# Second attention of a two-layer cross-attention block: a ring of seven score banks in units of four and three, and one bank for the sums

**Profile.** One profiled execution on the slowest core, in us unless ns is written; L12 is line 12 of the kernel. 1 busy time (PEld: TensorE's weight loads), 2 busy tenths in 40 slices (PEclk: granted clock), 3 DMA queues, 4 the chain that ended last, 5 costly groups with the idle time before them and its releaser, 6 DMA issues. The chain is left out here.

```text
span 1843.2 us, 22701 instructions
## 1 busy us (share of the span) xinstructions
PE 1566.4 (85%) x8229; PEld 601.5 (33%) x8229; DVE 857.6 (47%) x2331; ACT 1373.5 (75%) x1441; POOL 156.9 (9%) x154
## 2 busy tenths in 40 slices
PE   5689788898988984594789999999999999995896
PEld 3464244554554553543211111111111111112342
DVE  7677999999999998565220000000000000003334
ACT  5736778887887875312279999999999999993432
POOL 3640111111102011010000000000000000000000
PEclk8769899999999997697669999999999999998998
DMA  4340869869679698360000003200310000003200
GB/s 118 119 129 0 159 142 206 180 155 228 149 162 218 152 205 211 87 167 27 5 18 1 1 1 44 33 1 1 50 27 1 1 1 1 1 1 98 92 1 12
DMA packets 70414, 147.59 MB, mean 80 GB/s; under 512 B 22121, under 2 KB 40770, under 8 KB 69370
## 3 DMA queue, kind: packets, MB, share of 16 engines
q0 software_dynamic: 13616, 75.73, 20.6%
q1 hardware_dynamic: 56250, 69.50, 13.9%
q10 hardware_dynamic: 432, 0.85, 0.1%
HBM read 56.82 MB, written 14.02 MB: 38 GB/s over the span
## 5 line engine op out<-in xcount | busy, mean ns | idle before, releaser
L1937 ACT ACTIVATE ex<-ps 128x1536 f32<-128x1536 f32 x536 | 721.9, 1493 | 6.0 <-PE ps L1891 5.9
L1906 PE MATMUL ps<-ex,V 128*9 128x512 f32 x3200 | 419.8, 597 | 0.5 <-ACT ex L1937 0.4
L851 PE MATMUL ps<-K,qst 128*128 128x512 f32 (+1 forms) x832 | 393.6, 604 | 31.3 <-ACT srow L921 22.1
L1891 PE MATMUL ps<-Q,K 52*128 52x512 bf16 (+1 forms) x1632 | 322.7, 385 | 39.1 <-ACT ex L1937 34.2
L1947 DVE COPY o<-ps 9x512 f32<-9x512 f32 x32 | 22.0, 687 | 714.2 <-PE ps L1910 713.5
L1052 DVE MAX8 cand<-srow 128x8 f32<-128x200 f32 (+1 forms) x1024 | 318.3, 358 | 9.0 <-ACT srow L921 8.9
L1012 DVE SCALAR_TENSOR_TENSOR both<-srow,top,both 128x1536 f32<-128x1536 f32 (+1 forms) x128 | 239.3, 1870 | 24.6 <-ACT both L938 24.2
L921 ACT COPY srow<-ps 128x1024 f32<-128x1024 f32 (+1 forms) x224 | 205.0, 924 | 47.4 <-PE ps L851 46.4
L938 ACT ACTIVATE both<-srow,shift 128x1536 f32<-128x1536 f32 (+1 forms) x128 | 209.4, 1638 | 22.5 <-DMA both<-both 20.9
L1891 PEld LDWEIGHTS ps<-Q,K 52*128 52x128 bf16 (+1 forms) x1632 | 60.7, 94 | 448.2 <-ACT ex L1937 433.2
L851 PEld LDWEIGHTS ps<-K,qst 128*128 128x128 f32 x832 | 150.8, 198 | 168.0 <-issue 116.4
(11 more groups left out here) (331 smaller groups left out, 1056.5 us busy)
## 6 DMA issues: line engine op xcount, KB each, us to landing
both<-both POOLq DMA_DIRECT2D x69, 768.0 KB, 8.7
v_ring<-v_rows SPq DMA_DIRECT2D x84, 256.0 KB, 4.6
both<-both POOLq DMA_DIRECT2D x23, 898.0 KB, 13.1
K<-k_parts SPq DMA_DIRECT2D x48, 204.0 KB
k_parts<-kl SPq DMA_DIRECT2D x12, 384.0 KB, 2.7
shares<-share_rows SPq DMA_DIRECT2D x8, 512.0 KB, 9.5
V<-v_rows SPq DMA_DIRECT2D x4, 900.0 KB, 6.5
v_rows<-v1g SPq DMA_DIRECT2D x12, 288.0 KB, 3.7
```

What stands on the lines that cost most here:

```text
L851: last = M.matmul(ps[:, BANK_OF[item] + b, 0:c1 - c0], qst[:, h, :], K0[:, c0:c1], start=True, stop=True)
L1891: last = M.matmul(out, K1[rows_, quad % 2, hh // 2, keys], Q1[rows_, 4 * quad + hh, tb * TB:(tb + 1) * TB], start=True, stop=True, tile_po ...
L1906: last = M.matmul(out, V1[:, quad % 2, g, VW * j:VW * j + VW], ex1[:, slot(w, 4 * g + j), :], start=g == 0, stop=False, tile_position=(0, ...
L1937: C.activation(ex1[:, s:s + NBANK, :], ps[:, b:b + NBANK, :], ACT.Exp)\
```

**Starting point.**

- time, median of three: 1838.1 us (1837.76 to 1845.25)
- span of the profiled execution: 1843.2 us
- exponentials of this stage: first start 942.2 us, last start 1668.6 us, 536 of them
- 1360 to 1460 us, a stretch of the stage: PE busy 95.54 us, ScalarE 99.43 us, VectorE 2.75 us of 100
- granted TensorE clock in that stretch: 1.00 of full speed
- whole span: TensorE, ScalarE, VectorE busy: 85%, 75%, 47%

**Computes.**

```python
def _L1_xattn_ref(x, y, wq, bq, wk, bk, wv, bv, wo, bo):
    B, Sq, E = x.shape                     # 1, 1024, 128; y is 1 x 6404 x 96
    H, D = (16, 8)
    q = (x @ wq + bq).reshape(B, Sq, H, D).transpose(0, 2, 1, 3)
    k = (y @ wk + bk).reshape(B, -1, H, D).transpose(0, 2, 1, 3)
    v = (y @ wv + bv).reshape(B, -1, H, D).transpose(0, 2, 1, 3)
    scores = jnp.einsum('bhqd,bhkd->bhqk', q, k) / jnp.sqrt(D)
    attn = jax.nn.softmax(scores, axis=-1)
    out = jnp.einsum('bhqk,bhkd->bhqd', attn, v)
    return out.transpose(0, 2, 1, 3).reshape(B, Sq, E) @ wo + bo
```

**Modification.** The ring has seven banks, in units of four tiles (banks 0 to 3) and three (banks 4 to 6) in turn. The units run on across the passes: 460 of them for 8 x 201 tiles, the last with one tile. Within a unit the scores alternate between the two halves of the array's rows. The sums of every pass lie in bank 7, which is set to zero once; one copy of all 128 rows empties it after each pass, and the first sums of the next pass wait for that copy. The memset of the output tile on GpSimd is gone, and SBUF holds 14 slots of exponentials where it held 12.

```diff
-        NSLOT, NBANK = 12, 3
+        TOTAL = NPASS * NTILE
+        FOUR, THREE = 4, 3
+        RUN = FOUR + THREE
+        NSLOT = 2 * RUN
+        UNITS, tile = [], 0
+        while tile < TOTAL:
+            size = min(THREE if len(UNITS) % 2 else FOUR, TOTAL - tile)
+            UNITS.append(list(range(tile, tile + size)))
+            tile += size
...
+        LAST_UNIT = [UNIT_OF[tiles_of(*divmod(v, NG))[-1]] for v in range(NSUM)]
+        SUMS_BEHIND = [[v for v in range(NSUM) if LAST_UNIT[v] + 2 == u] for u in range(NU + 2)]
...
-                PL.memset(o1[:, :, :], 0.0).then_inc(S("o1_zero"), 1)
...
+                def scores(u):
+                    if u >= 2:
+                        pe.wait_ge(S("exped1"), u - 1)
+                    spots = [(tile, base_bank(u) + k) for k, tile in enumerate(UNITS[u])]
+                    rows = [[x for x in spots if place(x[0])[2] % 2 == a and place(x[0])[1] < FULL1] for a in range(2)]
+                    left = [x for x in spots if place(x[0])[1] == FULL1]
+                    if len(rows[1]) > len(rows[0]):
+                        rows.reverse()
+                    order = left + [x for pair in itertools.zip_longest(*rows) for x in pair if x is not None]
+                    for tile, b in order:
+                        last = score(tile, b)
+                    last.then_inc(S("scored1"), 1)
...
-                        if w >= 2:
-                            pe.wait_ge(S("o1_read"), 4 * (w - 1))
+                        if w >= 1:
+                            pe.wait_ge(S("o1_read"), w)
+                        else:
+                            pe.wait_ge(S("sums_zero"), 1)
                     for j in range(4):
-                        out = ps[32 * j:32 * j + VW, 6 + w % 2, :]
+                        out = ps[32 * j:32 * j + VW, 7, :]
...
+                for u in range(NU):
+                    scores(u)
+                    for v in SUMS_BEHIND[u]:
+                        values(v)
...
+                    s, b, n = base_slot(u), base_bank(u), len(UNITS[u])
+                    C.activation(ex1[:, s:s + n, :], ps[:, b:b + n, :], ACT.Exp)\
+                        .then_inc(S("exped1"), 1)
...
-                    for j in range(4):
-                        V.tensor_copy(o1[32 * j:32 * j + VW, quad, tb * TB:(tb + 1) * TB],
-                                      ps[32 * j:32 * j + VW, 6 + w % 2, :]).then_inc(S("o1_read"), 1)
+                    V.tensor_copy(o1[:, quad, tb * TB:(tb + 1) * TB], ps[:, 7, :]).then_inc(S("o1_read"), 1)
+                V.memset(ps[:, 7, :], 0.0).then_inc(S("sums_zero"), 1)
```

**Outcome.** Run time went down by 0.55%.

The changed kernel took 1828.45 us (median of four, 1826.88 to 1830.69) where the kernel before took 1839.15 (four runs, 1837.76 to 1845.25): a ratio of 0.9945, with a 95% interval of 0.9923 to 0.9967. It is 10.7 us faster, 0.55% by the ratio.

What follows compares the result with a forecast made beforehand. The prediction took ScalarE's exponentials to bound the second attention. Its terms, -4 (fixed parts), -2.1 (copies), -0.8 (last sums) and +1 (single bank), summed to about -6 us: 1832 us, range 1826 to 1838.

Steps and rivals of the forecast that it cites:

- ScalarE sets the pace: Second attention, about 942 to 1673 us: ScalarE's exponentials idle only 6.0 us in all, so busy TensorE hides behind them.
- Fewer exponentials, fewer fixed parts: Second attention: 460 exponentials instead of 536, same columns; 76 fixed parts of 0.05 us give back about 4 us.
- The end of the stage: After the last pass: four copies become one, 2.1 us saved; sums run under a short last exponential, some 0.8 us.
- The waits between passes: Between passes: ScalarE's wait of about 0.6 us, seven times, stays, as two groups of sums mostly end in one unit.
- the new order within a unit: Scores of the second attention: the alternating order shortens them, which only gives TensorE more slack.
- The wait for the single bank: Next pass's first sums wait for a 0.7 us copy, partly under scores: 0.15 us a pass on ScalarE, about +1 us.
- The strongest way to the other side: Second attention: TensorE's clock falls in places, some twenty units about 1.2 us late each, near 1856 us; slower: 0.07.
- The chances: Whole kernel's time: 0.2 for faster by over 0.5%, 0.73 for within 0.5%, 0.07 for slower.

**Why the prediction was right, and which of its steps missed.**

The time forecast was 1832 us within 1826 to 1838, and 1828.45 us was measured. The change forecast was 6 us off the time of before, and 10.7 were measured: the time lies within the range although one term of the sum had the wrong sign, and that it does so is in part luck. The main cause of the gain is the unit size, four and three tiles in place of three: with both units set back to three, and all else of the change kept, the second attention took 730.8 us from its first exponential to the next stage, against 722.15 with the change and 733.2 before. The size of the units thus brings 8.7 of the 11.0 us, and the single copy at the end most of the rest.

**ScalarE sets the pace: right.** In the changed kernel it is busy 99.7 of 100 us in the middle of the stage, TensorE 92.2.

**Fewer exponentials, fewer fixed parts: right, at most a little small.** The forecast took 0.05 us for the fixed part of an exponential, 4 us for the 76 that go. With each exponential over four banks cut in two, 230 more of them cost 14.4 us, 0.063 each, so 4.8 us for 76. By the median distances between starts (0.904 us over two banks, 1.757 over four) it is 0.051 each, 3.9 us for 76. The Trainium skill's page "ScalarE: Activation LUTs" (What ACT_TABLE_LOAD costs) states 186 ns plus 0.833 ns a column and an overlap of about 93 ns between neighbours; an estimate from it is 93 ns left for each, 7.1 us for 76. The slope agrees with the copies here (0.836 ns), the fixed part does not: 0.051 to 0.063 us was measured, and the measurement decides.

**The end of the stage: right.** Forecast were 2.1 us for four copies that become one, and 0.8 for sums that run under a short last exponential. From the last exponential's end to the next stage the time fell from 5.30 to 2.65 us. The copies are 2.84 and 0.69 us, a difference of 2.15; the other 0.5 is the last exponential, now of a single tile, that ends while the sums are still at work.

**The waits between passes: the step that failed.** The forecast said that the wait of about 0.6 us at each end of a pass stays, because two groups of sums still mostly fall behind one unit, that the wait for the single copy adds 1 us, and that shorter scores "only" give TensorE slack. From the start of the first exponential to the end of the last, the time fell by 8.4 us; 3.9 to 4.8 of this are the exponentials saved, and the other 3.6 to 4.5 us are time lost between exponentials that went away, where 1 us more had been put down. The traces record 3.0 of them: ScalarE's idle time before the exponentials fell from 6.0 to 3.0 us, at the seven ends of passes from 4.2 to 2.0 and in the first microseconds of the stage from 1.8 to 0.8. The rest stands in no row as idle time.

The step overlooked two things. The first is where the unit boundaries fall. The forecast said "mostly" and yet kept the wait at all seven ends. The two last groups of sums of a pass come together behind one unit at five of the seven ends; at the first and the third the boundary lies between them, and there the wait of 0.57 us is gone. At the other five the waits fell from 3.0 us in all to 2.0.

The second is that TensorE's slack is what such a wait is paid from. Two halves of the array's rows write two tiles of scores at a time, so three tiles and four take it about the same: records of three scores last 0.60 us and of four 0.61, while five take 0.82. The Trainium skill's page "TensorEngine Tiling (Array Packing)" (Tiling Modes, Key Properties) says that separate tiles run matmuls in parallel, and the trace agrees, with these numbers. A unit of three leaves one half unused in its second step: six tiles in four steps before, seven tiles in four steps now. The records of all scores fell from 322.7 to 280.7 us. When two groups of sums come together at the end of a pass, TensorE then starts less behind and catches up sooner. The run in which a unit of four writes one tile twice bears this out: with the same exponentials and the same copies, TensorE is busy 96.4% of the time and the stage is 6.7 us longer, with 4.9 us of waits at the ends of passes for 2.0. It overdoes the effect, as its five scores also make exponentials late inside the passes. The forecast credited the new order within a unit with the shorter scores. That was wrong too: with the new order and units of three every end of a pass cost 0.58 us, as before; neighbours in a unit of three alternated between the halves already.

**The wait for the single bank: smaller than forecast where it was measured.** The forecast put it at 1 us on ScalarE. At the ends of passes TensorE waits 0.2 to 0.4 us for the copy, 1.8 in all. With units of three the time from the first exponential's start to the last one's end was as long with one bank of sums as with two (727.7 and 727.9 us); with units of four and three its price was not measured by itself.

**The strongest way to the other side, a falling TensorE clock:** it did not come. The granted clock was 1.00, the level of 2.4 GHz, from 950 to 1650 us, the ends of passes with their waits included. A longer wait shows that the danger was real: with four copies of 2.84 us in all between passes TensorE stood still for 2.0 to 2.5 us at each end. At four of the seven ends its granted clock then fell (at one of them to 0.66 over five microseconds, part of them at the level of 1.2 GHz), at three it stayed at 1.00, and the stage took 744.9 us, slower than before the change.

**The chances.** Most weight, 0.73, lay on a change within 0.5%. The measured 0.55% lies just outside, in the 0.2 for a larger gain, and its interval of 0.33 to 0.77% reaches across the border. The sum stopped at 6 us for lack of these 3.6 to 4.5 us, against 1 us the other way.

**What stays open.** Units that begin anew in each pass made the stage no longer (721.9 us) while the whole kernel took 1823.92 us; that difference lies ahead of the stage, and no run explains it. How the lost time that went away divides between the shorter scores, the longer exponential and the place of the unit boundaries is not measured: the run that writes a tile of each unit of four twice loads TensorE about one point more than before, and no run moves the boundaries alone. Why the waits at the start of the stage fell by 1 us was not tested either.

**What to carry to other kernels.**

When one engine sets the pace and another feeds it at over 90% load, a small relief of the feeder can be worth nearly as much as fewer instructions on the pacing engine: look at what the feeder does in the stretches where the pacing engine waits, not at its average slack. Choose unit sizes that fill what the array does in parallel; here a unit of three tiles cost TensorE as much as one of four. See, too, where their boundaries fall: at the two ends of passes where one lay between the last two groups of sums, the wait was gone. Before two banks of sums become one, see that the emptying is one short instruction: one copy of 0.69 us for each pass went nearly unnoticed, four of 2.84 us in all made the stage 22.8 us longer.

**What the runs showed of the hardware that was not expected.**

A record of ScalarE can hold time in which it stands behind the one ahead. The groups of the changed kernel by line and shape:

```profile
L1972 ACT ACTIVATE ex<-ps 128x2048 f32<-128x2048 f32 x230 | 505.9, 2200 | 1.5 <-PE ps L1911 1.4
L1972 ACT ACTIVATE ex<-ps 128x1536 f32<-128x1536 f32 x229 | 407.0, 1777 | 1.5 <-PE ps L1911 1.4
```

and with the fifth score:

```profile
L1974 ACT ACTIVATE ex<-ps 128x2048 f32<-128x2048 f32 x230 | 437.4, 1902 | 4.3 <-PE ps L1911 4.0
...
L1974 ACT ACTIVATE ex<-ps 128x1536 f32<-128x1536 f32 x229 | 339.4, 1482 | 2.3 <-PE ps L1911 2.3
```

The same exponential over three banks reads 1493 ns before the change, 1777 ns after it and 1482 ns with the fifth score, and of these three stages the one with the longest records is the shortest. The median distance from the start of such an exponential to the next start is 1.33 us in all three. Longer records here mean that the scores lay ready before ScalarE was free. Durations of such records are no price; the distance from one start to the next is.

The other surprise is the clock after a short stop. With four copies between passes TensorE stood still for 2.0 to 2.5 us at each of seven ends. At four of them the scores behind the stop took 1.03 or 1.04 us where they take 0.60 or 0.61 otherwise, and the granted clock was below 1.00 (0.66 over five microseconds at the end at 1405 us); at the other three it stayed at 1.00. The length of the stop alone does not tell the two apart: the clock fell behind one of 2.00 us and held behind three of 2.42 and 2.43 us, and no run shows what decides. In the changed kernel, stops of 1.0 us inside the passes and of 0.2 to 0.4 us at their ends left the granted clock at 1.00.
